# Layer 2: the last chunk's products moved from the projection block to the start of the attention block

### Which function is being tuned?

```python
def _L2_cond_ref(hidden, w, ln_g, ln_b, Wg, bg, Wb, bb, Wqkv, bqkv, Wp, bp, W1, b1, W2, b2, num_heads):
    ...
    h = _sln(hidden, w, ln_g, ln_b, Wg, bg, Wb, bb)
    qkv = (h @ Wqkv.T + bqkv).reshape(B, N, num_heads, hd, 3)
    q = jnp.moveaxis(qkv[..., 0], 2, 1)
    k = jnp.moveaxis(qkv[..., 1], 2, 1)
    v = jnp.moveaxis(qkv[..., 2], 2, 1)
    energy = jnp.einsum('bhqd,bhkd->bhqk', q, k)
    att = jax.nn.softmax(energy, axis=-1) / D ** 0.5
    out = jnp.einsum('bhqk,bhkd->bhqd', att, v)
    ...
```

### What does the change do?

Chunk 3's products, and those of V of chunk 2, leave `layer2_qkv`. A new class, `RestOfProducts`, makes them in the block of `NarrowPairs`: V of chunk 2 and Q/K of chunk 3 (12 groups) ahead of the first row product, V of chunk 3 (4 groups) one group behind each of the first four pairs of row products. The 48-row products without a reader are gone; from the seventh slot of the run-in on, two products of 128 rows without a reader stand behind each pair of row products, four more ahead of the first score, and one in each half step of the first two steps of pair 0. ScalarE empties the banks, GpSimd subtracts the low parts and adds V's bias, and SyncE stores chunk 2 behind pair 1's loads and chunk 3 at turn 0. The load of layer 3's weights moves from turn 0 to turn 1. (`attach_rest` only hands the class its banks and tiles.)

```diff
+class RestOfProducts:
+
+    PIECES = [("v", 0, 0), ("v", 0, 1), ("qk", 1, 0), ("qk", 1, 1), ("qk", 1, 2), ("qk", 1, 3), ("v", 1, 0), ("v", 1, 1)]
+    FIRST, GROUPS, CHUNKS, HD = 12, 16, (NC - 2, NC - 1), D // H
+    FILL = 6
+
+    def __init__(self, g, wparts, xparts, bc, br):
+        self.g, self.V, self.wparts, self.xparts, self.bc, self.bv = g, g["V2"], wparts, xparts, bc, br[:, 2:3 * D:3]
+
+    def attach(self, s, score, ob, raw, tree):
+        tree = tree.rearrange("p n w -> p (n w)")
+        self.banks = [score[0], score[1], score[2], ob, score[0], score[1], score[2], ob]
+        room = [raw[:, n * C:(n + 1) * C] for n in range(6)] + [tree[:, n * C:(n + 1) * C] for n in range(2)]
+        self.hi, self.lo = ([a.bitcast(F32R) for a in r] for r in (room[0:4], room[4:8]))
+        self.sums, self.his, self.fulls, self.los, self.values, self.biased, self.stored = (s.sem(f"rest_{n}") for n in (
+            "sums", "hi", "full", "lo", "values", "biased", "stored"))
+
+    def pe_wait_bank(self, pe, n):
+        if n in (4, 5):
+            pe.wait_ge(self.values, 2 * (n - 3))
+        if n in (6, 7):
+            pe.wait_ge(self.his, n - 5)
+            pe.wait_ge(self.fulls, n - 5)
+
+    def pe_wait_score(self, pe, v):
+        if v < 2:
+            pe.wait_ge(self.his, 3 + v)
+            pe.wait_ge(self.fulls, 3 + v)
+        else:
+            pe.wait_ge(self.values, 6)
+
+    def pe_wait_out(self, pe):
+        pe.wait_ge(self.values, 8)
+
+    def pe_group(self, pe, i):
+        n, half = divmod(i, 2)
+        what, c, j = self.PIECES[n]
+        u = self.CHUNKS[c] % 2
+        if half == 0:
+            self.pe_wait_bank(pe, n)
+        if what == "qk":
+            i_, m = divmod(j, KF)
+            for p_, (x, y) in enumerate(PASSES):
+                mm = pe.matmul(self.banks[n][:, :], self.wparts[x][:, half, i_, m * P:(m + 1) * P],
+                               self.xparts[y][:, u, half, :], start=half == 0 and p_ == 0, stop=half == 1 and p_ == 2)
+        else:
+            t = 2 * j + half
+            for kf in range(KF):
+                for p_, (x, y) in enumerate(PASSES):
+                    mm = pe.matmul(self.banks[n][:, half * D:(half + 1) * D], self.xparts[x][:, u, kf, t * P:(t + 1) * P],
+                                   self.wparts[y][:, kf, 2, :], start=kf == 0 and p_ == 0, stop=kf == KF - 1 and p_ == 2)
+        if half:
+            mm.then_inc(self.sums, 1)
+
+    def pe_first(self, pe):
+        for i in range(self.FIRST):
+            self.pe_group(pe, i)
+
+    def pe_slot(self, pe, n):
+        if n < self.GROUPS - self.FIRST:
+            self.pe_group(pe, self.FIRST + n)
+        if n == self.FILL:
+            self.pe_wait_out(pe)
+        if n >= self.FILL:
+            self.pe_fill(pe, 2)
+
+    def pe_fill(self, pe, n):
+        for i in range(n):
+            pe.matmul(self.banks[3][:, :], self.wparts[0][:, 0, 0, 0:P], self.xparts[0][:, 1, 0, :], start=True, stop=True)
+
+    def values_at(self, c, t0, t1):
+        return self.V[:, H:2 * H, (self.CHUNKS[c] * TC + t0) % TB:(self.CHUNKS[c] * TC + t1 - 1) % TB + 1, :]
+
+    def act_program(self, act):
+        for n, (what, c, j) in enumerate(self.PIECES):
+            act.wait_ge(self.sums, n + 1)
+            if what == "qk":
+                i_, m = divmod(j, KF)
+                b = self.bc[:, m, i_:i_ + 1]
+                act.activation(self.hi[j], self.banks[n][:, :], ACT.Identity, bias=b).then_inc(self.his, 1)
+                act.activation(self.lo[j].bitcast(F32), self.banks[n][:, :], ACT.Identity, bias=b).then_inc(self.fulls, 1)
+                continue
+            for t in range(2):
+                act.activation(self.values_at(c, 2 * j + t, 2 * j + t + 1).rearrange("p n t d -> p (n t) d"),
+                               self.banks[n][:, t * D:(t + 1) * D].rearrange("p (n d) -> p n d", d=self.HD),
+                               ACT.Copy).then_inc(self.values, 1)
+
+    def pool_bias(self, pool, c):
+        pool.wait_ge(self.values, 4 * (c + 1))
+        v = self.values_at(c, 0, TC)
+        bv = self.bv.rearrange("p (n d) -> p n d", d=self.HD).unsqueeze(2).broadcast_to([P, H, TC, self.HD])
+        pool.tensor_tensor(v, v, bv, ALU.add).then_inc(self.biased, 1)
+
+    def pool_program(self, pool):
+        self.pool_bias(pool, 0)
+        for j in range(4):
+            pool.wait_ge(self.his, j + 1)
+            pool.wait_ge(self.fulls, j + 1)
+            pool.tensor_tensor(self.lo[j], self.lo[j].bitcast(F32), self.hi[j].bitcast(F32), ALU.subtract).then_inc(self.los, 1)
+        self.pool_bias(pool, 1)
+
+    def sp_store(self, sp):
+        n = P // self.HD
+        for j in range(4):
+            qk, m = divmod(j, KF)
+            for part, (src, made) in enumerate(((self.hi, self.his), (self.lo, self.los))):
+                sp.wait_ge(made, j + 1)
+                sp.dma_start(self.g["q2k2"][qk][H + m * n:H + (m + 1) * n, part, :, C:2 * C],
+                             src[j].bitcast(F32)).then_inc(self.stored, 16)
+
+    def sp_wait_stored(self, sp):
+        sp.wait_ge(self.stored, 8 * 16)
...
-        self.second_load, self.last_stores, self.first_pair, self.second_pair = later
+        self.second_load, self.rest, self.first_pair, self.second_pair = later
 
     def need(self, eng, sem, value):
         if value > 0:
...
         return (1 - phase, i, 2 * phase + i) if mr < self.N else (1 - i, phase, 2 * phase + i)
 
     TURNS = range(-2, B * H // 2 + 1)
+
+    def attach_rest(self, s):
+        self.rest.attach(s, self.score, self.ob, self.side.raw, self.side.tree)
 
     def sp_program(self, sp):
         hd = self.hd
...
         self.second_load(sp)
         for m in self.TURNS:
             if m == 0:
+                self.rest.sp_store(sp)
+            if m == 1:
                 for sem, value in self.pending:
                     sp.wait_ge(sem, value)
+                self.rest.sp_wait_stored(sp)
                 self.side.sp_load(sp, 0)
             if m == 3:
                 self.side.sp_load(sp, 1)
...
             if c == 1:
                 mm.then_inc(self.rowsums, 1)
 
-        def ahead_of_scores(t, h, c):
-            r = 64 * h
-            pe.matmul(self.score[2 - 2 * h][:, :], self.Q[0][r:r + self.SPLIT, t * P:(t + 1) * P],
-                      self.K[0][r:r + self.SPLIT, c * C:(c + 1) * C], start=True, stop=True)
-
         def score(m, k, h, c, place):
             u, r = m % self.SLOTS, 64 * h
             v = 4 * (TB * m + k) + place
             if k == 0 and place == 0:
+                if m == 0:
+                    self.rest.pe_fill(pe, 4)
                 pe.wait_ge(self.shifted, 8 * 16 * (m + 1))
             self.need(pe, self.exps, v - 2)
+            if v < 3:
+                self.rest.pe_wait_score(pe, v)
             pe.matmul(self.score[v % 3][:, :], self.K[u][r:r + self.SPLIT + 2, k * P:(k + 1) * P],
                       self.Q[u][r:r + self.SPLIT + 2, c * C:(c + 1) * C], start=True, stop=True).then_inc(self.scores, 1)
 
...
             if k == 0 and part == 0:
                 pe.wait_ge(self.staged, m + 1)
                 self.need(pe, self.ocopied, m)
+                if m == 0:
+                    self.rest.pe_wait_out(pe)
             at, w = (part * C // 2, C // 2) if 0 < k < TB - 1 else (0, C)
             for h in range(2):
                 for c in range(2):
...
             if at + w == C:
                 mm.then_inc(self.mixed, 1)
 
+        self.rest.pe_first(pe)
         for m in self.TURNS:
             for k in range(TB):
                 mr, tr = self.ahead(m, k)
...
                             row(mr, tr, phase, c)
                         if self.there(m):
                             score(m, k, *self.part(mr, phase, c))
-                        elif m < 0 and self.there(mr):
-                            ahead_of_scores(tr, 1 - phase, c)
+                    if m < 0 and self.there(mr):
+                        self.rest.pe_slot(pe, (TB * mr + tr) * 2 + phase)
+                    if m == 0 and k < self.LAG:
+                        self.rest.pe_fill(pe, 1)
                     mine, kk = (m, k - self.LAG) if k >= self.LAG else (m - 1, k - self.LAG + TB)
                     if self.there(mine) and (phase == 0 or 0 < kk < TB - 1):
                         mix(mine, kk, phase)
...
             self.need(act, self.stored[m % 2], 16 * self.STORES * (m // 2))
             act.activation(self.osb[:, m % 2, :], self.ob[:, :], ACT.Copy).then_inc(self.ocopied, 1)
 
-        self.last_stores(act)
+        self.rest.act_program(act)
         for sem, value in self.pending:
             act.wait_ge(sem, value)
         for m in self.TURNS:
...
             for h in range(2):
                 ins = pool.tensor_copy(self.vs[:, m % self.SLOTS, h, :, 0:self.hd], self.V[:, 2 * m + h, :, :])
             ins.then_inc(self.staged, 1)
+            if m == 0:
+                self.rest.pool_program(pool)
         for c in range(NC // B):
```

(34 more changed lines are left out.)

### What did one profiled run look like?

How to read it: one execution, slowest core, us unless ns; L and a number is a source line. 1 busy time by engine, 2 the same in 40 slices (tenths; PEclk the granted TensorE clock), 3 DMA queues, 4 the chain that set the end, 5 groups by cost and what they waited for, 6 DMA issues and landing times. The chain is left out here.

```text
span 1888.0 us, 37453 instructions
## 1 busy us (share of the span) xinstructions
PE 1750.5 (93%) x14461; PEld 1156.5 (61%) x14461; DVE 1431.1 (76%) x2470; ACT 1151.4 (61%) x2061; POOL 758.1 (40%) x674
## 2 busy tenths in 40 slices
PE   7999999998999999998999699999999999994697
PEld 4776589797533333345777455566666666483597
DVE  5666755764779999987887688788888888566795
ACT  3333333533168888876677577777777777543486
POOL 3456630374140401001666555554454544305244
PEclk8999999999769999998999899999999999997699
DMA  5000000201523211312779945455556565125463
GB/s 165 1 1 28 15 1 1 68 1 56 174 71 106 55 41 44 66 32 73 226 229 280 245 99 123 117 114 124 117 120 146 145 146 138 30 95 179 116 201 65
DMA packets 196193, 191.28 MB, mean 101 GB/s; under 512 B 64496, under 2 KB 154352, under 8 KB 195760
## 3 DMA queue, kind: packets, MB, share of 16 engines
q1 hardware_dynamic: 190768, 180.50, 35.8%
q0 software_dynamic: 3072, 4.20, 1.3%
q10 hardware_dynamic: 2176, 4.19, 0.6%
HBM read 121.20 MB, written 67.37 MB: 100 GB/s over the span
## 5 line engine op out<-in xcount | busy, mean ns | idle before, releaser
L1623 POOL TENSOR_SCALAR l3h_prob<-l3h_prob,l3h_inv 128x1024 f32<-128x1024 f32 x256 | 283.4, 1119 | 286.2 <-DVE l3h_inv L1583 286.2
L1823 DVE TENSOR_REDUCE l2h_nm<-l2h_rowb 128x1 f32<-128x1024 f32 x256 | 302.9, 1217 | 23.4 <-PE l2h_rowb L1755 22.3
L1576 DVE TENSOR_REDUCE l3h_nmax<-l3h_score 128x1 f32<-128x1024 f32 x256 | 309.4, 1214 | 13.4 <-PE l3h_score L1513 8.9
L1874 ACT ACTIVATE l2h_pT<-l2h_score 128x512 f32<-128x512 f32 x512 | 273.8, 598 | 53.4 <-PE l2h_score L1771 34.9
L1606 ACT ACTIVATE l3h_prob<-l3h_score,l3h_nmax 128x1024 f32<-128x1024 f32 x256 | 282.2, 1112 | 3.6 <-DVE l3h_nmax L1576 3.4
L1568 DVE COPY l3h_pT<-l3h_ring 128x512 f32<-128x512 f32 x256 | 175.5, 686 | 96.2 <-PE l3h_ring L1526 96.2
L1538 PE MATMUL l3h_out<-l3h_pT,l3h_vs 128*64 128x512 f32 x1024 | 247.3, 604 | 0.8 <-ACT l3h_osb L1599 0.8
L1570 ACT ACTIVATE l3h_pT<-l3h_ring 128x512 f32<-128x512 f32 x256 | 154.0, 602 | 140.0 <-PE l3h_ring L1526 140.0
L1526 PEld LDWEIGHTS l3h_ring<-ident,l3h_prob 64*128 64x128 f32 x4096 | 158.9, 138 | 127.3 <-POOL l3h_prob L1623 111.7
L1526 PE MATMUL l3h_ring<-ident,l3h_prob 64*128 64x64 f32 x4096 | 176.3, 225 | 9.7 <-POOL l3h_prob L1623 8.0
L1785 PE MATMUL l2h_out<-l2h_pT,l2h_vs 128*32 128x256 f32 (+1 forms) x1792 | 160.9, 433 | 0.0
(11 more groups left out here) (484 smaller groups left out, 4168.8 us busy)
## 6 DMA issues: line engine op xcount, KB each, us to landing
q3first<-l_q SPq DMA_DIRECT2D x64, 256.0 KB, 4.4
l3h_Q<-l_q SPq DMA_DIRECT2D x64, 256.0 KB, 4.1
l_q<-l3qkv_hi SPq DMA_DIRECT2D x16, 512.0 KB, 5.3
l_q<-l3qkv_lo SPq DMA_DIRECT2D x16, 512.0 KB, 4.5
l_k<-l3qkv_hi SPq DMA_DIRECT2D x16, 512.0 KB, 4.6
l_k<-l3qkv_lo SPq DMA_DIRECT2D x16, 512.0 KB, 3.3
k3first<-l_k SPq DMA_DIRECT2D x64, 128.0 KB, 4.4
l3h_vs<-l_v SPq DMA_DIRECT2D x32, 256.0 KB, 2.8
```

Of the source, the lines that this page charges most:

```text
L1576: dve.tensor_reduce(self.nmax[:, g % 4:g % 4 + 1], self.score[g % 2][:, :], AX.X, ALU.max, negate=True).then_inc(self.maxes, 1)
L1623: pool.tensor_scalar(self.prob[:, q, :], self.prob[:, q, :], self.inv[:, q:q + 1], self.vscale, ALU.mult, ALU.mult).then_inc(self.scaled, 1)
L1823: dve.tensor_reduce(self.nm[:, mr % 2, at:at + 1], self.rowb[h][:, :], AX.X, ALU.max, negate=True).then_inc(self.maxes, 1)
L1874: act.activation(self.pT[:, g % 4, h, c * C:(c + 1) * C], self.score[v % 3][:, :], ACT.Exp).then_inc(self.exps, 1)
```

### What were the times without the change?

| what | value |
|---|---|
| time, median of 3 runs | 1889.25 us (1888.72 to 1890.21) |
| the profiled execution: its own time, its span | 1889.76 us, 1888.0 us |
| mean granted TensorE clock over the span | 0.952 |
| busy over the span: TensorE, VectorE, ScalarE, GpSimd | 1750.5, 1431.1, 1151.4, 758.1 us |
| the 256 maxima of layer 2 (L1823) | 302.9 us busy, 1217 ns each, first at 491.47 us |
| first score's exponent on ScalarE | after an idle time of 34.3 us |
| granted clock, 440 to 446, 448 to 454, 456 to 495 us | 1.00, 0.50, 1.00 |
| TensorE without a break again after its gap near 448 us | from 449.59 us |
| granted clock, 490.7 to 495, 496 to 548, 550 to 560 us | 1.00, 0.50, 1.00 |
| granted clock, 600 to 800 us | 1.00 |
| in 600 to 700 us: TensorE, VectorE, ScalarE busy | 98.73, 95.56, 87.14 us |
| from the maximum at 550.77 us to the end of the last (826.6 us) | 217 maxima, 1.27 us each |

### Did it help?

Change in run time: +1.6%.

The changed kernel took 1920.0 us (median of 4 runs, 1918.46 to 1921.99) against 1889.73 us (median of 4, 1888.72 to 1891.68) for the kernel before on the same chip: ratio 1.0156, 95% interval 1.0135 to 1.0178, so about 30 us slower. The profiled execution took 1919.63 us, its span is 1917.9 us.

A forecast was written before the change was run, and what follows sets the result against it. TensorE bounds until the first row product, then VectorE's maxima, with TensorE fully busy at half clock. Start +5.2, V +0.5, run-in -0.6, half-clock loss -9.7, filling and extra products +1.0: -3.6, so 1885.6 us; 1880 to 1896 in 8 of 10.

The forecast's parts named there:

- If the 128-row products hold full clock: Run-in of layer 2: at full clock the run-in gives back 0.6 us and the 9.7 us stay saved.
- The price of an unread product: Run-in at half clock: two row and two unread products take 1.7 us a gap instead of 1.24.
- The prediction's losing case: Clock stays half through the run-in: 8 us more over 18 gaps, nothing saved later, about 1903 us; slower had chance 0.18.
- The 9.7 us after the run-in: From 521.98 to 550.77 us, 15 maxima need 19.1 us at the later pace; 9.7 us lost, counted as saved.
- The later weight load: Later load of layer 3's weights: said to lie off the path, with no time charged.
- The later start: First row product at 496.0 instead of 490.73: TensorE idle until 485.4, then 8.3 us of products; 5.2 us later.
- The charge: Moved products after the idle spell: half clock at first, full some 4.5 us after work resumed, charged 2.2 us.
- Chunk 3's V: Four gaps of the run-in: 0.72 us beside 0.46 of row products, against 1.24; perhaps 0.5 us.

### Why was the prediction wrong?

The main cause of the 30 us is the pair of 128-row products without a reader (unread products) behind each pair of row products. In the run-in, the 24 maxima ahead of the first score, the clock fell to half, and then a slot of two row and two unread products held TensorE for 2.30 us where VectorE needs 1.24. With the unread products alone left out, the kernel went from 1920.0 us (1.0156 of the kernel before) to 1900.0 us (1.0059, interval 1.0033 to 1.0085). Put into the kernel before in place of its 48-row ones, with nothing moved, they made it 1907.0 us and the run-in 20.6 us longer; the whole change made it 20.4 us longer. The second cause is the later load of layer 3's weights: without the unread products, holding GpSimd's centring of these weights back until it missed VectorE's cast brought the ratio from 1.0059 to 1.0001 (0.9977 to 1.0025).

- **"If the 128-row products hold full clock": the step that failed.** The forecast of 1885.6 us rested on it, and the granted clock fell at 503.7 us, 1.5 us after the first of them. The products themselves were enough to hold it, but they began in the seventh slot, after two slots of 48-row products alone with a wait of 0.83 us; which of these two let it fall is not shown. Begun two slots earlier they kept full clock until 3 us behind the first score. Nor did they bring it back: TensorE was busy for 40.00 of 40 us at half clock. The Trainium skill's page "TensorE: Matmul & The Clock Gate", Part 1, has sustained busy time release the throttle ("activity releases the throttle"). The trace agrees for the moved 128-row products, where full clock came back 3.5 us after they began, and disagrees for this stretch, where the measured 40 us decide.
- **The price of an unread product was too low.** It was read as 0.227 us at full clock from a long stream of 128-row products. Between row products a pair takes 0.66 us at full clock (1.32 a slot) and 1.15 at half (2.30 a slot). The prediction's losing case, 1903 us with the clock at half, had 1.7 a slot. Four in a row took 2.00 us at half clock, so a run of n costs about 0.43 n + 0.3 us; the 0.3 (0.2 at full clock) is my estimate, from these rows, of one change between 48-row and 128-row products. The Trainium skill's page "TensorEngine Tiling (Array Packing)", Key Properties, says that changing the tiling mode drains TensorE; that extra 0.2 to 0.3 us agrees with it. So the 1903 us of the losing case were 17 us short, above all by these slots (18 of them, each 1.06 us over VectorE's 1.24 and not 0.46: 11 us) and by the second fall of the clock, which was not in it.
- **What they replaced was free.** The 48-row unread products of the kernel before ran at the same time as the row products, on the other half of the rows, and the run-in took 30.5 us at half clock for most of it. That is 1.27 us a maximum, the same as later at full clock. With no unread products at all the changed kernel took 31.7 us for it, the slots with chunk 3's V included. So full clock had almost nothing to give in the run-in: VectorE set the pace there even at half clock (23.75 us busy in the 25 from 496 us on). Held at full clock by unread products it took 34.2 us, which is longer.
- **The 9.7 us after the run-in.** The prediction read them as lost to half clock between the run-in and 550 us, and counted them as saved by holding the clock. The kernel without unread products went through maxima 25 to 48 in 31.4 us instead of 39.1, though its clock was half until 534 us: it came back some 3 us after the first mixes, in the kernel before only after 22 us. These 7.7 us were won without the products that were meant to win them. Why the clock came back so late before, and 11.3 us after the first mixes in one other kernel, stays open; each is one profiled execution.
- **The later weight load, which the prediction put off the path: wrong.** Loaded one turn later, the weights were centred at full pace of the maxima. GpSimd's 3.62 us subtraction held VectorE's 16-column cast for 2.71 us (3.11 and 3.03 in two variants), TensorE stood 2.65 us, the clock fell to half for 17 us, and 16 maxima took 30.2 us instead of 20.3. The three kernels with the long cast all show this second fall; the five without it do not. The Trainium skill's page "GPSIMD Engine Reference", Specifications, has GpSimd share its SBUF interfaces with VectorE, with contention when the VectorE instruction is in a two-port performance mode or has two SBUF inputs. That the cast ended together with the subtraction agrees with such sharing; no run here shows the mode of the cast.
- **The later start came out near its forecast.** The forecast was a first row product 5.2 us later, since the first block cannot end before SyncE's loads are out and 8.3 us of products follow, at half clock at first. Measured: TensorE idle for 6.58 us, then 10.06 us of products, so half clock cost about 1.7 us where 2.2 was charged. (The charge was read from the last return of full clock, said to be 4.5 us after work resumed; from 449.59 to 454.3 us it is 4.7.) The first row product and the first maximum came 2.5 us later. But the projection's last products had ended 1.7 us earlier than in the profile before, so the change itself cost 4.2 us. Chunk 3's V made four slots of 1.56 us instead of 1.24: 1.3 us, where 0.5 was forecast.

With both causes removed the changed kernel equals the kernel before. In its profile the first maximum is 4.3 us later, the run-in 1.2 us longer, and maxima 25 to 48 take 7.7 us less. So the later start and the slots of V take back most of what the earlier return of the clock gives; the 2.4 us left at the last maximum do not show in the times.

### What carries over to other kernels?

Before putting work without a reader on an engine to keep its clock up, compare the pace of the engine that waits for it at both clocks: where VectorE already sets the pace at half clock, as in this run-in (1.27 us a maximum, as later at full clock), there is nothing to win and a slot to lose. Such a product must fit into the gap at the lower clock too, with the change to and from its shape, and it must begin early enough: begun 1.5 us before the fall it did not hold the clock, begun two slots earlier it did. When a load is moved, look up what its consumer on another engine will then run beside.

### What did the runs show of the hardware?

- A TensorE that was busy all the time stayed at 1.2 GHz for 51 us, 40 of them with 128-row and 48-row products in turn. The same mixture, begun two slots earlier, held 2.4 GHz for 28 us. In the kernel before with the same mixture, begun 4.3 us after the fall, TensorE stayed at 1.2 GHz for the 52 us to the first mixes.
- Full clock came back 1.6 to 3.2 us after the first mixes in six of the eight kernels, in the others after 11.3 and 22 us.
- A 0.17 us cast on VectorE took 2.71 to 3.11 us beside one GpSimd subtraction of 128x2048, and where TensorE then stood for 2.65 us, half clock returned 4.4 us after the standstill began.
